# Ten late taps moved to ScalarE and GpSimd, the head's drive and y to VectorE, three residual sums into earlier slots

**Trace summary.** One profiled execution on the slowest core, in us unless ns is written; L12 is line 12 of the kernel. 1 busy time (PEld: TensorE's weight loads), 2 busy tenths in 40 slices (PEclk: granted clock), 3 DMA queues, 4 the chain that ended last, 5 costly groups with the idle time before them and its releaser, 6 DMA issues.

```text
span 381.8 us, 22562 instructions; the slowest of 8 cores (378.7 to 381.8 us)
## 1 busy us (share of the span) xinstructions
PE 348.9 (91%) x8918; PEld 333.3 (87%) x8918; DVE 276.0 (72%) x1522; ACT 306.8 (80%) x1503; POOL 216.5 (57%) x409
## 2 busy tenths in 40 slices
PE   0688988999999999999999999999999998979896
PEld 0576877999999999999999899899899987979785
DVE  2566587548555799874467689988677878898884
ACT  4488889978998798889887898888888888976814
POOL 1675656722552157437743497578545764896750
PEclk9999999999999999999999999999999999998999
DMA  4997501000100100001001000010001000100003
GB/s 120 262 328 231 161 5 31 5 5 7 57 5 4 55 8 5 4 16 49 3 5 59 2 7 4 6 58 4 3 3 61 6 3 5 57 31 3 3 2 110
DMA packets 6824, 17.14 MB, mean 45 GB/s; under 512 B 1728, under 2 KB 3008, under 8 KB 6720
## 3 DMA queue, kind: packets, MB, share of 16 engines
q1 hardware_dynamic: 6544, 15.44, 12.8%
q10 hardware_dynamic: 144, 0.27, 0.2%
q0 software_dynamic: 32, 0.00, 0.0%
HBM read 14.62 MB, written 1.08 MB: 41 GB/s over the span
## 4 chain that ended last, share of the span: by engine, by line
PE 68%; DVE 14%; ACT 8%; issue 4%; DMA 4%; SPq 0%; POOL 0%; DVEq 0%; ACTq 0%; POOLq 0%
PE rnn_bank L532 21%; PE hid_bank L532 20%; PE spike_bank L532 14%; PE y_bank L532 14%; DVE dve_bank L985 4%; ACT minus_kept L776 3%; DMA rows<-big_w 3%; DVE hid_lo L1079 2%; ACT w_split L790 1%; DMA small<-small_w 1%; DVE u_mem L1019 1%; DVE w_split L1050 1%; ACT hid_hi L822 1%; ACT h_split L784 1%; DVE h_split L1028 1%
## 5 line engine op out<-in xcount | busy, mean ns | idle before, releaser
L532 PE MATMUL rnn_bank<-h_split,wh_split 128*128 128x40 f16 (+3 forms) x3060 | 131.0, 182 | 12.3 <-ACT h_split L784 5.8
L776 ACT ACTIVATE minus_kept<-u_mem,minus_a 128x4 f32<-128x4 f32 x510 | 123.1, 293 | 18.5 <-DVE u_mem L1019 17.2
L532 PEld LDWEIGHTS rnn_bank<-h_split,wh_split 128*128 128x128 f16 x3060 | 109.8, 98 | 21.8 <-ACT h_split L784 8.9
L532 PE MATMUL hid_bank<-stream_split,w_split 128*128 128x128 f16 (+1 forms) x1728 | 119.7, 214 | 2.5 <-DVE act_g L1059 2.5
L1019 DVE TENSOR_TENSOR u_mem<-spike_bank,minus_kept 128x8 f32<-128x8 f32 x256 | 41.8, 163 | 79.9 <-PE spike_bank L532 56.6
L532 PEld LDWEIGHTS hid_bank<-stream_split,w_split 128*128 128x128 f16 x1728 | 92.8, 98 | 2.6 <-DVE act_g L1059 2.6
L532 PE MATMUL spike_bank<-spikes,v_split 128*128 128x40 f16 (+3 forms) x2040 | 91.9, 180 | 1.8 <-DVE spikes L1022 1.1
L532 PE MATMUL y_bank<-hid_hi,w_split 128*128 128x128 f16 (+1 forms) x864 | 90.5, 214 | 1.3 <-DVE hid_lo L1079 0.8
L1196 POOL TENSOR_TENSOR hid<-hid,gates_all 128x256 f32<-128x256 f32 (+1 forms) x72 | 59.0, 821 | 38.6 <-ACT hid L814 27.8
L1207 POOL TENSOR_TENSOR tap_sum<-tap_sum,tap_product 128x128 f32<-128x128 f32 (+2 forms) x114 | 64.5, 575 | 26.4 <-ACT tap_product L837 26.2
L532 PE MATMUL y_bank<-hid_lo,w_split 128*128 128x128 f16 (+1 forms) x432 | 74.5, 214 | 0.0
(11 more groups left out here) (144 smaller groups left out, 424.3 us busy)
## 6 DMA issues: line engine op xcount, KB each, us to landing
rows<-big_w SPq DMA_DIRECT2D x14, 512.0 KB, 9.9
gates_all<-gates_scratch SPq DMA_DIRECT2D x7, 512.0 KB, 3.8
stream<-x_t SPq DMA_DIRECT2D x1, 896.0 KB, 15.2
small<-small_w SPq DMA_DIRECT2D x1, 772.0 KB, 5.8
small<-small_w SPq DMA_DIRECT2D x1, 571.0 KB, 12.8
gates_all<-gates_scratch SPq DMA_DIRECT2D x2, 256.0 KB, 3.1
out_t<-stream SPq DMA_DIRECT2D x2, 256.0 KB, 2.6
small<-small_w SPq DMA_DIRECT2D x1, 384.0 KB, 5.1
```

Of the source, the lines that this page charges most:

```text
L532: last = nc.tensor.matmul(out, w, v, start=first and j == 0, stop=j == len(pairs) - 1, skip_group_check=True)
L776: nc.scalar.activation(minus_kept[(s + 1) % 2][:, k, :], u_mem[:, k, :], ACT.Copy, scale=minus_a[:, k, 0:1]).then_inc(kept, 1)
```

**Starting point.**

| what | before |
|---|---|
| median of the runs | 384.08 us |
| the profiled execution's own time | 383.83 us |
| its span, on core 1, the slowest | 381.8 us (the other cores 378.7 to 381.5) |
| busy share of the span: PE, DVE, ACT, POOL | 91%, 72%, 80%, 57% |
| one product of a tap on ACT, mean of all shapes | 435 ns |
| head's z sum, drive and y on POOL, 64 x 832 each | 1.94, 1.96 and 2.34 us |
| head's scan on DVE, 64 x 832 | 1.88 us, from 366.26 |
| last group's y on DVE | 376.03 to 376.51 us |

**Task.**

```python
x = x + rnn(x)          # h = tanh(x_t @ Wx.T + h @ Wh.T), 256 steps
x = x + spikes(x)       # 256 steps
x = x + moe(x)
# layer 3, K = 32 taps, N = 64 states
conv = conv_b + sum(x_pad[:, k:k + L, :] * conv_w[k, 0] for k in range(K))
proj = conv @ Wp + bp
B_t, C_t = softplus(proj[..., :N]), tanh(proj[..., N:])
u = x @ Ws + bs
state = decay * state + dt * B_t * u_t      # a scan over 256 steps
y = C_t * state
x = x + y @ Wo + bo
```

**Modification.** Ten taps of the last group (five, times two halves) leave DVE's list: ACT multiplies them and GpSimd adds them to `tap_sum`, after the slots. DVE makes the head's z sum, drive and y, and then the last group's; all its output adds come behind the last group's y. The residual sums of chunks 1, 3 and 5 are made in slots 275, 279 and 283, with the banks of the outputs renumbered. In the last group's projection the skip products move into the folded taps, `conv` comes next and `tap_sum` last. ACT's copy of chunk 1's output comes behind the last group's tanh.

```diff
-OWN_TAPS[-1] += range(EARLY_TAPS, TAPS - FOLDED // KD)
+LATE_SUMMED = TAPS - FOLDED // KD - EARLY_TAPS
+RESIDUAL_AT = {275: 1, 279: 3, 283: 5}
-        out_banks = [view(b, P) for b in (*rnn_bank, spike_bank, y_bank, *hid_bank[1:], dve_bank)]
+        out_banks = [view(b, P) for b in (y_bank, rnn_bank[0], hid_bank[1], rnn_bank[1], hid_bank[2], spike_bank, dve_bank, rnn_bank[0], y_bank)]
+        COPIED, BANK_BEFORE = range(1, CHUNKS, 2), {7: 1, 8: 0}
...
@@ PE: fold_taps, project(LAST_GROUP), slots, end
+                    if f == 0:
+                        products(ps_last[0:N_STATE, 1, 0:n], [(skip[:, k, :], stream[:, k, in_stream(own)]) for k in range(KD)], first=False)
...
-                    products(post[0:N_STATE, 1, 0:n], skip_products, first=False)
-                    pe.wait_ge(product_added, KD * additions(q + 1))
-                    products(post[:, 0, 0:n], [(proj[:, k, :], tap_sum[q % 2][:, k, 0:n]) for k in range(KD)], first=False)
                     pe.wait_ge(taps_done, sum(GROUP_TAPS))
...
+                else:
+                    pe.wait_ge(product_added, KD * (additions(q + 1) + LATE_SUMMED))
+                    last = products(post[:, 0, 0:n], [(proj[:, k, :], tap_sum[q % 2][:, k, 0:n]) for k in range(KD)], first=False)
...
+                if g in RESIDUAL_AT:
+                    c = RESIDUAL_AT[g]
+                    pe.wait_ge(x3_done, c + 1)
...
+                    residual(c)
...
-                if c in COPIED:
+                if c == 7:
                     residual(c)
                 outputs(c)
@@ ACT, after the slots
             soften(HEAD, 0)
+            act.wait_ge(x3_done, CHUNKS)
+            for j in range(KD * LATE_SUMMED):
...
+                act.wait_ge(product_added, KD * (a - 2) + kd + 1)
+                nc.scalar.activation(tap_product[a % 2][:, kd, 0:n], stream[:, kd, at:at + n], ACT.Copy, scale=taps[:, kd, k:k + 1]).then_inc(product_done, 1)
...
-            copy_out(COPIED[0])
             nc.scalar.preload_act_table_set("gelu_and_others")
             c_copy(LAST_GROUP)
-            for c in COPIED[1:]:
+            for c in COPIED:
                 copy_out(c)
@@ DVE, after the slots
-            for i in range(OWN_EARLY, GROUP_TAPS[LAST_GROUP]):
-                if i == OWN_EARLY + SCAN_AFTER:
-                    scan(HEAD, 0)
-                tap(LAST_GROUP, i)
-            add_out(0)
-            add_out(2)
+            dve.wait_ge(soft_done, 2)
+            nc.vector.tensor_tensor(z_pos[:, HEAD], z_pos[:, HEAD], z_abs[:, HEAD], ALU.add).then_inc(head_driven, 1)
+            dve.wait_ge(head_driven, 1)
+            nc.vector.tensor_tensor(turned(drive, HEAD), by_time(z_pos, HEAD), by_time(u_t, HEAD), ALU.mult).then_inc(head_driven, 1)
+            scan(HEAD, 0)
+            dve.wait_ge(scanned, 1)
+            nc.vector.tensor_tensor(by_time(y_t, HEAD), by_time(c_t, HEAD), turned(state, HEAD), ALU.mult).then_inc(head_read, 1)
...
             scan(LAST, 1)
-            add_out(4)
...
-            for c in range(6, CHUNKS):
+            for c in range(CHUNKS):
                 if c not in COPIED:
                     add_out(c)
@@ GpSimd, after the slots: the head's z sum, drive and y are taken out, and
+            for j in range(KD * LATE_SUMMED):
+                i, kd = divmod(j, KD)
+                n, a = group_size(LAST_GROUP), additions(LAST_GROUP + 1) + i
+                pool.wait_ge(product_done, KD * (sum(SUMMED_TAPS) + i) + kd + 1)
+                pool.wait_ge(product_added, KD * (a - 1) + kd + 1)
+                to = tap_sum[LAST_GROUP % 2][:, kd, 0:n]
+                nc.gpsimd.tensor_tensor(to, to, tap_product[a % 2][:, kd, 0:n], ALU.add).then_inc(product_added, 1)
```

More of the change, by code:

```diff
@@ L468, in build @@
         POST_COPIES = 4
-        SCAN_AFTER = 4
-        COPIED = range(1, CHUNKS, 2)
+        COPIED, BANK_BEFORE = range(1, CHUNKS, 2), {7: 1, 8: 0}
         added_before = lambda c: sum(d not in COPIED for d in range(c))
@@ L640, in fold_taps @@
                 pe.wait_ge(folds_done, FOLDED)
+                own = group(LAST_GROUP)
                 for f in range(FOLDED):
@@ L662, in project @@
                     last = products(post[0:N_STATE, 1, 0:n], skip_products, first=False)
+                else:
+                    pe.wait_ge(product_added, KD * (additions(q + 1) + LATE_SUMMED))
+                    last = products(post[:, 0, 0:n], [(proj[:, k, :], tap_sum[q % 2][:, k, 0:n]) for k in range(KD)], first=False)
                 last.then_inc(post_sums, 1)
             def residual(c):
-                if c >= len(out_banks):
-                    wait_out(pe, c - len(out_banks))
+                if c in BANK_BEFORE:
+                    wait_out(pe, BANK_BEFORE[c])
                 for mt in range(KD):
-                    products(out_banks[c % len(out_banks)][:, mt, 0:CHUNK_TOKENS[c]], [(identity, stream[:, mt, in_stream(chunk(c))])], first=mt == 0)
+                    products(out_banks[c][:, mt, 0:CHUNK_TOKENS[c]], [(identity, stream[:, mt, in_stream(chunk(c))])], first=mt == 0)
             def outputs(c):
@@ L677, in outputs @@
                     pe.wait_ge(last_read, 1)
-                if c not in COPIED and c >= len(out_banks):
-                    wait_out(pe, c - len(out_banks))
+                if c not in COPIED and c in BANK_BEFORE:
+                    wait_out(pe, BANK_BEFORE[c])
                 for mt in range(KD):
-                    last = products(out_banks[c % len(out_banks)][:, mt, 0:CHUNK_TOKENS[c]], [(w_out_dt[:, mt * P:(mt + 1) * P], y_t[:, chunk(c)])], first=mt == 0 and c not in COPIED)
+                    last = products(out_banks[c][:, mt, 0:CHUNK_TOKENS[c]], [(w_out_dt[:, mt * P:(mt + 1) * P], y_t[:, chunk(c)])], first=mt == 0 and c not in COPIED)
                 last.then_inc(out_sums, 1)
@@ L718, in _ @@
                     project(PROJECT_AT.index(g))
+                if g in RESIDUAL_AT:
+                    c = RESIDUAL_AT[g]
+                    pe.wait_ge(x3_done, c + 1)
+                    if c < 5:
+                        pe.wait_ge(x1_done, 2 * T // SPIKE_STEPS)
+                    else:
+                        pe.wait_ge(spiked, T)
+                        pe.wait_ge(gate_ops, GATE_OPS * (CHUNKS - 1) + 1)
+                    residual(c)
             pe.wait_ge(x3_done, CHUNKS)
@@ L847, in _ @@
             soften(HEAD, 0)
+            act.wait_ge(x3_done, CHUNKS)
+            for j in range(KD * LATE_SUMMED):
+                i, kd = divmod(j, KD)
+                n, k, a = group_size(LAST_GROUP), EARLY_TAPS + i, additions(LAST_GROUP + 1) + i
+                at = group(LAST_GROUP).start + k * B
+                act.wait_ge(product_added, KD * (a - 2) + kd + 1)
+                nc.scalar.activation(tap_product[a % 2][:, kd, 0:n], stream[:, kd, at:at + n], ACT.Copy, scale=taps[:, kd, k:k + 1]).then_inc(product_done, 1)
             def copy_out(c):
@@ L851, in copy_out @@
                 for kd in range(KD):
-                    nc.scalar.activation(stream[:, kd, in_stream(chunk(c))], out_banks[c % len(out_banks)][:, kd, 0:CHUNK_TOKENS[c]], ACT.Identity, bias=out_bias[:, kd:kd + 1]).then_inc(out_copied, 1)
+                    nc.scalar.activation(stream[:, kd, in_stream(chunk(c))], out_banks[c][:, kd, 0:CHUNK_TOKENS[c]], ACT.Identity, bias=out_bias[:, kd:kd + 1]).then_inc(out_copied, 1)
             z_copies(LAST_GROUP)
             soften(LAST, 1)
-            copy_out(COPIED[0])
             nc.scalar.preload_act_table_set("gelu_and_others")
             c_copy(LAST_GROUP)
-            for c in COPIED[1:]:
+            for c in COPIED:
                 copy_out(c)
@@ L1008, in add_out @@
                     at = stream[:, kd, in_stream(chunk(c))]
-                    nc.vector.scalar_tensor_tensor(at, out_banks[c % len(out_banks)][:, kd, 0:CHUNK_TOKENS[c]], out_bias[:, kd:kd + 1], at, ALU.add, ALU.add).then_inc(out_done, 1)
+                    nc.vector.scalar_tensor_tensor(at, out_banks[c][:, kd, 0:CHUNK_TOKENS[c]], out_bias[:, kd:kd + 1], at, ALU.add, ALU.add).then_inc(out_done, 1)
             for g in range(SLOTS):
```

**Estimate beforehand.** PE's own matmuls were taken to bound the last projection and DVE's five output adds the end. Minus 1.9, plus 0.3 (stores), plus 0.3 (residuals), minus 0.7 (clock) gave near minus 2.0 us: 382.0 us, range 380.0 to 384.2.

**After the run.** The edit cost 1.0% of the run time.

The changed kernel takes 388.69 us (median, 387.69 to 390.31) against 384.66 us for the kernel before on the same chips: a ratio of 1.0105, with a 95% interval of 1.0076 to 1.0133. It is slower by some 4 us where 2 us less were forecast.

What follows compares the result with a forecast made beforehand.

Steps and rivals of the forecast that it cites:

- the ten adds: Ahead of the last projection: GpSimd's adds, 0.62 us each from near 362.3, end near 368.6, before PE needs them.
- the tail at PE's full clock: Behind the last projection: PE runs without a pause, and three residual sums of some 0.64 us each leave it.
- The head's drive and y: On DVE after its 14 taps: add and drive 1.1 us each, scan 1.88 us, head ready near 370.3.
- taking taps from DVE brings little there: Last projection: PE waits only 0.51 us for conv, so without that wait it ends near 370.4 instead of 371.04.
- The residual sums in the earlier slots: Last chunks' slots: 1.9 us of PE work expected nearly free, at most 0.5 us, entered as plus 0.3 us.
- a fall of the clock: Behind PE's 2.48 us idle time in the last chunks' slots: a shorter hole might spare some, minus 0.7 us.
- The way to a slower time that the forecast named: Last slots: residuals delay hidden matmuls GpSimd and DVE wait for, 1.9 us come back, 384.6 us; slower 0.10.
- four stores close together: At the kernel's end: the four stores come closer together, which may give back 0.3 us.
- the other order of the adds: Tail: last group's y near 374.4, then DVE's five output adds end at 377.1 against 378.99, gaining 1.9 us.

**Why the forecast failed.**

The change lost 4 us because it set GpSimd's ten late adds beside long DVE operations that read two operands from SBUF. The adds grew from 0.59 to as much as 2.17 us each, the last one ended at 372.32 us instead of near 368, PE stood idle for 3.2 us ahead of the last product, and its clock fell to 1.2 GHz for the whole tail. With the four DVE operations cut to a few columns, so that the head's y is not made, the kernel took 381.86 us instead of 388.69; with PE given unused matmuls during the wait 385.3 us; both against 384.2 to 384.7 before.

**The step that failed.** The forecast said that the ten adds, at 0.62 us each, would end near 368.6, before PE needs them. That took the price of an add as the same whatever DVE does beside it. It was read from two adds of the kernel before, 1.24 us from 358.20. Beside them DVE had two short operations, also with both operands in SBUF, and a tap, which has its sum in PSUM:

```profile
357.94 1.04 DVE L1079 TENSOR_TENSOR hid_lo<-hid,hid_hi 128x128 f16<-128x128 f32 x2 [0.78 <-ACT hid_hi L822]
358.91 0.41 DVE L985 SCALAR_TENSOR_TENSOR dve_bank<-stream,small,dve_bank 128x192 f32<-128x192 f32 x1
```

The two `hid_lo` took 0.45 and 0.50 us, and each add, of 0.64 us, ended 0.45 us behind one of them. So being held up may be in that price already, but beside such short operations it adds hardly 0.05 us. In the changed kernel an add took 0.59 us as long as DVE made taps, until 364.5. Beside the head's z sum, drive, scan and y, of 1.0 to 2.05 us, it was 1.47, 1.81, 2.17 and 1.91 us, one add for each operation of DVE. With DVE made to wait for the adds, all ten took 0.59 to 0.60 us. The Trainium skill, page "SBUF — State Buffer", section "Who interferes with whom", states that a DVE instruction with two SBUF inputs contends with a GpSimd instruction that reads SBUF, and that one with at most one SBUF input, outside DVE's 2-port modes, does not. By that rule the old distribution of the work (taps with PSUM sums on DVE, the head's z sum and drive on GpSimd) runs side by side and the new one cannot; the trace agrees, with 0.59 us beside the taps and up to 2.17 us beside the head. No run changed only the place of an operand; that the four DVE operations hold the adds up is shown, that it is by their two SBUF operands rests on this agreement.

**What it set off.** The forecast reckoned the tail at PE's full clock. In the slowest core of the changed kernel the granted clock was 1.00 until 371, 0.61 in the microsecond behind it and 0.50 to the end, and an output of a chunk took 0.85 us from start to start instead of the 0.44 at full clock. With 16 unused matmuls put into the wait it stayed at 1.00, and 2.8 us came back, though the adds were as late as ever. The Trainium skill, page "TensorE: Matmul & The Clock Gate", section "HAM oscillation — how this bites in real kernels", describes a PE that waits between bursts of matmuls and starts the next one on the lower clock; the trace agrees, with a granted clock of 0.50 behind the wait of 3.2 us.

**A size that was off.** The head's drive and y were estimated at 1.1 us each on DVE, from a z sum of a quarter of the width; they take 1.57 and 1.55 us even with GpSimd idle, so the head's four operations need 6.1 us, and the adds 5.5 us. One after the other they do not fit into PE's 9.4 us from x3, the last chunk's input to the convolution, to the end of conv: with the head put behind the adds, PE waited 3.7 us for the head instead, the clock fell again, and the time was 387.9 us.

**What held.** PE is done with folds, skip and conv 9.4 us behind x3, so taking taps from DVE brings little there, as forecast. The residual sums in the earlier slots were forecast to cost 0.3 us and, as a part chance, to spare 0.7 us of a fall of the clock: 0.4 us gained. The direction was right and the size too small. PE's idle time at 343 us shrank from 2.5 to 1.1 us, the clock stayed at 1.00 where it had been 0.50 for more than two microseconds, and x3 came 1.47 us earlier. That is the clock's doing: one core of the kernel before had the same wait of 2.5 us, but its clock did not fall there, and its x3 came 32.0 us behind its last spike step, the value of all cores after. With the residuals moved alone the kernel took 381.19 us (ratio 0.9929), 3.0 us less than before, 1.6 of it from the shorter list of the tail. The way to a slower time that the forecast named, the residuals delaying the slots, did not happen.

**The stores, and a number that was luck.** The forecast gave 0.3 us for four stores close together. With all output adds behind the last y, and the tail at the full clock or most of it, the span ends 3.95 us behind the last add instead of 2.8 (in the run with the added matmuls and in the one with the head cut), so it is 1.2 us. That is more than what the other order of the adds brings: with the head cut, the last add ends 16.5 us behind x3, with the residuals alone 17.2, and the times are 381.86 and 381.19 us. So the 381.86 us are near the forecast of 382.0 by luck: the residuals bring the gain, and the moved taps show none.

**The sum.** Minus 1.47 us ahead of x3, plus 3.4 to the end of the projection, plus 1.9 behind it make 3.8 us; the medians differ by 4.0.

**What to carry to other kernels.**

When work is moved to GpSimd, look at what DVE will run beside it, where its operands lie and how long each operation is: a price of 0.6 us, read beside taps with a PSUM operand or beside operations of half a microsecond, did not hold beside operations of 1 to 2 us with two SBUF operands. An instruction that is held up shows as busy and long, not as waiting, so compare its single durations and not the busy share. Where PE's idle time grows by some microseconds, look at the granted clock behind it; work moved into such a hole can gain more than its own time, as 1.9 us of residual sums gained 3.0 here.

**What the runs showed of the hardware that I had not expected.**

- DVE and GpSimd took turns: four DVE operations of 1.0 to 2.05 us let four adds through, and DVE paid too (drive 1.85 instead of 1.57 us, y 1.77 instead of 1.55). The scan behaves as the others: an add of 2.17 us ran beside it, and it took 2.05 us instead of 1.89. Cut to 4 columns, the four operations still took 0.51 to 0.61 us each, beside adds of 0.58 to 0.59 that were no longer held up; an operation of 64 x 4 in the tail, with GpSimd idle, took 0.22.
- In the kernel before, PE waits 2.5 us for `act_g` on every core, but only on seven of the eight the clock fell to 0.50 there. On core 1, idle from 341 to 343, it fell when PE was already at work again, and was back at 1.00 by 348, with f16 matmuls running. In the tail of the changed kernel it fell within the wait and was still at 0.50 at 380, though PE was busy without a gap from 373, with f32 matmuls. That they are f32 does not explain it by itself: on core 0 of the changed kernel the clock was 0.50 from 360 to 362 and back at 1.00 by 363, during the f32 products of the folded taps. Why it did not come back in the tail was not tried.
- The drive and y, whose operands are turned from sequence order to time order, take 1.57 and 1.55 us for 64 x 832 elements where the z sum, with no turn, takes 1.02 us.
